# A selective scan's drives and step sizes: repeated by fp32 selection from 32-row tiles, built on GpSimd, in an alternating order on VectorE

## The chip, the cores and the metric

One core of one Trainium2 chip runs the whole program. The metric is device time in microseconds (us): the median of the runs shown. Before the change it is 2536.08 us (2534.12 to 2538.73, three runs). Engines are named as in the profile: PE (TensorE matmul), PEld (its weight loads), DVE (VectorE), ACT (ScalarE), POOL (GpSimd), SP or SPq (SyncE and its DMA queue).

## The reference, cut to what matters

Two layers, each a token mixer and a feed-forward part, over 32 sequences of 256 tokens with 128 features. The change touches only the mixer of the second layer, a selective state-space scan with 256 inner channels and 16 states per channel:

```python
xv = silu(conv1d(x @ W_in) + conv_b)              # 4 taps, 256 channels
ssm = xv @ W_x                                    # dt_raw (8), B (16), C (16)
delta = softplus(dt_raw @ W_dt + b_dt)            # step size
dA  = exp(delta[..., None] * A)                   # decay, per channel and state
dBx = delta[..., None] * B[:, :, None, :] * xv[..., None]     # drive
h_t = dA_t * h_(t-1) + dBx_t                      # recurrence over tokens
y = einsum('bldn,bln->bld', h, C) + xv * D
return y @ W_out
```

Its result is normalized over the 128 features (mean taken out, divided by the standard deviation) and added to the stream, before the last layer part. So any constant that is the same for all 128 features of a token drops out of `y @ W_out`.

## The kernel before, in words

The program runs setup, attention, routing, experts, `scan_layer` and `rotation` one after the other, with a barrier between them. Only `scan_layer` changes, and four casts in `setup` that made its selection matrix.

`scan_layer` takes two sequences at a time (a pair, 512 columns), 16 pairs in all (`PAIRS`). Step k of the program works on five pairs at once: the front of pair k (`a`: load, transpose, convolution, silu, softplus), the middle of pair k-1 (`b`: B and C repeated, step size and u = step size times xv spread out), the states of pair k-2 (`states`), the output of pair k-3 (`o`) and its normalization (`fin`, one step later). The steps 5 to 14 are a hardware loop over two steps. Every engine has its own function (`sp_step`, `pe_step`, `act_step`, `dve_step`, `pool_step`) whose body is a loop over n = 0 to 15, one n for each of 16 groups of states. The order on an engine is the order of the text; engines meet in counting semaphores.

One group n holds 8 channels times 16 states on the 128 partitions, for two channel blocks side by side, so 1024 columns. For each n:
- PE repeats u into PSUM (`u_row`, bank pair `BD[n % 2]`) and the step size (`d_row`, two banks `DL`). `u_row(n)` waits for recurrence n-2 to be over (`n_h`), `d_row` for the decays that read its bank (`n_da`). PE asks for `u_row(n + 2)`, then `d_row(n + 3)`, at every n.
- ACT makes the decay, exp(step size times A), from `DL` (`decays`, L1690), three groups ahead.
- DVE multiplies the repeated u by B in place in PSUM (`drive`, L1796), then runs the recurrence (`scan`, L1805, one scan instruction over 1024 columns), which reads decay and `BD` and writes h.
- POOL multiplies h by C (`product`, L1844), and PE sums over states (`y_quad`, L1595, four matmuls in four 32-column tiles of the array, every second n).

DVE's order before is: recurrence 0, recurrence 1, drive 2, drive 3, recurrence 2, recurrence 3, and so on; the drives stand in twos behind every odd recurrence. Between them stand three other pieces: the statistics of the output (L1817 to L1822) after n = 0, the step size itself (`delta`, L1827) after n = 2 and u (`u_in`, L1831) after n = 3.

The repetition before is a bf16 matmul over 128 rows: step size and u are each cut into three bf16 parts (hi, mid, lo) that add up to the fp32 value. ACT makes hi and mid by casts (L1725, L1738, L1741, L1753), POOL the rests and lo by subtraction (L1856, L1864, L1868, L1871), and SP copies the parts with 24 DMAs a pair (`spread`, L1521) into tiles `d3` and `u3`, where the three parts of 32 channels lie below one another. A 0/1 matrix `sel_u` then picks and adds the three parts in one matmul (L1568, L1581). PE starts on a pair's u and step size when all DMAs have landed (`u_in_sem`, `d_in_sem`).

The other work of PE in a step stands at fixed n: transposes at 0, B and C (`projected`, L1610) at 1 and 2, convolution at 3, 5 and 6 (L1602; four taps for one half at 3), W_x at 8, W_dt at 10 and 11 (L1660), W_out at 13. All are fp32 matmuls; a 512-column fp32 matmul shows as two records.

Of the kernel before, what the change touches and what calls it, by code (L numbers as in the profile page):

```python
# [25 lines left out]
P = 128  # L26
# [38 lines left out]
def program(nc, dram, out):  # L65

    ctx = ExitStack()
    with ctx:
# [12 lines left out]
        def keep(name, shape, dtype=fp32):  # L81
# [10 lines left out]
            sel_u=keep("sel_u", [P, 4, P], bf16),  # L92
# [59 lines left out]
def setup(nc, dram, d, c, banks):  # L152


    with ExitStack() as ctx:
# [71 lines left out]
        def _(dve):  # L227
# [23 lines left out]
            for r in range(4):  # L251
                chain(dve.tensor_copy(c["y_sel"][:, r, 8 * r:8 * r + 8], of_eight[:, :]))
                chain(dve.tensor_copy(c["sel_u"][:, r, :].rearrange("p (n e) -> p n e", e=8),
                                      c["sel_cols"][:, 8 * r:8 * r + 8].unsqueeze(1).to_broadcast([P, NS, 8])))
# [1175 lines left out]
def scan_layer(nc, d, c, psum):  # L1430
# [13 lines left out]
    with ExitStack() as ctx:  # L1444
        s = semaphores(nc, ctx, "scan", """
            cleared_pad x_loaded0 x_loaded1 a_t a_xt a_conv a_xc a_silu a_ssm a_dtr a_dt a_pre a_abs a_exp a_u1 a_log a_back a_lost a_soft
            b_br b_cr b_b b_c b_delta b_u b_dh b_dr b_dm b_dl b_uh b_ur b_um b_ul
            u_in0 u_in1 d_in0 d_in1 v_in0 v_in1
            n_u n_d n_da n_dbx n_h n_hc n_skip n_y n_yt
            w_y2_loaded w_proj w_ob w_st w_mv w_ln w_neg w_rs w_nm w_on w_y3 w_stored""")  # L1450
# [13 lines left out]
        delta = sb("delta", [P, DHV, STEP])  # L1464
        u_in = sb("u_in", [P, DHV, STEP])
        rest = sb("rest", [P, DHV, STEP])
        d_hi, d_mid, d_lo = (sb(f"d_{n}", [P, DHV, STEP], bf16) for n in ("hi", "mid", "lo"))
        u_hi, u_mid, u_lo = (sb(f"u_{n}", [P, DHV, STEP], bf16) for n in ("hi", "mid", "lo"))
        d3 = two("d3", [P, DHV, 4, STEP], bf16)
        u3 = two("u3", [P, DHV, 4, STEP], bf16)  # L1470
# [13 lines left out]
        stats_w = sb("w_stats", [P, TS, 6])  # L1484
        mv_w = sb("w_mean_var", [P, TS, 2])
        ln_w = sb("w_ln", [P, TS])
        rs_w = sb("w_rstd", [P, TS])
        nm_w = sb("w_shift", [P, TS])
        neg_w = sb("w_neg", [P, TS])
        hold = sb("c_hold", [P, 1])  # L1490
# [3 lines left out]
        x_loaded, u_in_sem, d_in_sem, v_in = ([s[f"{n}{i}"] for i in range(2)] for n in ("x_loaded", "u_in", "d_in", "v_in"))  # L1494
# [6 lines left out]
        PARTS = 3 * 4 * 16  # L1501
# [12 lines left out]
        def sp_step(sp, k, half, p, a, b, states, o, fin):  # L1514
# [3 lines left out]
            def spread(dst, src, part, sem):  # L1518

                for st in range(4):  # L1520
                    sp.dma_start(dst[part:part + 32, :, st, :], src[32 * st:32 * st + 32, :, :]).then_inc(sem, 16)  # L1521

# [3 lines left out]
            if b:  # L1526
# [17 lines left out]
            if b:  # L1544
                sp.wait_ge(s["b_dm"], reg(k * 1))
                spread(d3[q], d_mid, 64, d_in_sem[q])
                sp.wait_ge(s["b_dl"], reg(k * 1))
                spread(d3[q], d_lo, 96, d_in_sem[q])
                sp.wait_ge(s["b_um"], reg(k * 1))
                spread(u3[q], u_mid, 64, u_in_sem[q])  # L1550
                sp.wait_ge(s["b_ul"], reg(k * 1))
                spread(u3[q], u_lo, 96, u_in_sem[q])


        def pe_step(pe, k, half, p, a, b, states, o, fin):
# [3 lines left out]
            def u_row(n):  # L1559
# [3 lines left out]
                if n == NS:  # L1563
                    pe.wait_ge(u_in_sem[q], PARTS * (half + p))
# [979 lines left out]
```

## Time and profile before

| | |
|---|---|
| median of the runs shown | 2536.08 us |
| the profiled execution | 2520.99 us, span 2519.2 us |
| mean granted clock of PE | 0.887 |
| PE / PEld busy | 1869.6 us (74%) / 962.0 us (38%) |
| DVE busy | 1759.7 us (70%) |
| ACT busy | 1530.5 us (61%) |
| POOL busy | 1178.2 us (47%) |
| scan: first to last instruction of the block | about 1282 to 2295 us |

A view by windows adds the busy time of every engine in a stretch, with the granted clock. The timeline gives instructions in order of time, equal neighbours merged (`x2` is two instructions; the time beside the start is from the first start to the last end, so it can run over the start of the next). A bracket at the end says how long the engine was idle before, and what released it. The view by lines groups instructions by line, with busy time, mean ns and the idle time before them.

### The profile page before, as it was taken

How to read it: one execution, taken by the hardware profiler on the slowest of the kernel's cores; microseconds unless marked ns; L12 is line 12 of the kernel's file. 1: busy time of each engine (PE TensorE's matmuls, PEld its weight loads, DVE VectorE, ACT ScalarE, POOL GpSimd, SP SyncE). 2: the span in 40 equal slices, each digit the busy share in tenths (PEclk: the TensorE clock that was granted, in tenths of full speed). 3: DMA queues.
4: the chain of work that ended last, by engine and by line, in shares of the span. 5: the costliest groups of instructions: out<-in, count | busy, mean ns of one | idle time of the engine just before them, and what ended most of it. 6: DMA issues, size and time to landing. Idle time of an engine off the chain costs nothing. (4 is left out here: it accounts for less than half of the span.)

```text
span 2519.2 us, 38595 instructions
## 1 busy us (share of the span) xinstructions
PE 1869.6 (74%) x11556; PEld 962.0 (38%) x11637; DVE 1759.7 (70%) x3740; ACT 1530.5 (61%) x2852; POOL 1178.2 (47%) x750
## 2 busy tenths in 40 slices
PE   3587887887787775388737787877788878664997
PEld 0354554454454443387612222222222222212443
DVE  4656566565666523255516999999999999995786
ACT  1576666676666642265526666766666666644876
POOL 1121122222112200266626889899888998971000
PEclk7899999999999876699968999999989998877998
DMA  3010000010000000122112112111111121103332
GB/s 137 13 30 23 23 23 26 23 39 23 22 22 31 18 14 9 50 61 72 47 46 54 46 51 59 46 46 46 46 46 49 47 53 52 47 17 87 95 93 73
DMA packets 129583, 113.66 MB, mean 45 GB/s; under 512 B 14560, under 2 KB 116112, under 8 KB 129056
## 3 DMA queue, kind: packets, MB, share of 16 engines
q1 hardware_dynamic: 122656, 93.71, 13.9%
q0 software_dynamic: 6784, 18.10, 2.2%
q8 instruction: 83, 1.36, 0.2%
q14 instruction: 60, 0.49, 0.1%
HBM read 38.01 MB, written 27.61 MB: 26 GB/s over the span
## 5 line engine op out<-in xcount | busy, mean ns | idle before, releaser
L1844 POOL TENSOR_TENSOR hc<-h,c_rep 128x1024 f32<-128x1024 f32 x256 | 614.0, 2414 | 104.9 <-DVE h L1805 99.0
L1805 DVE TENSOR_TENSOR_SCAN h<-decay,bank 128x1024 f32<-128x1024 f32 x256 | 572.6, 2268 | 0.0
L1690 ACT ACTIVATE decay<-bank,neg_a_r 128x510 f32<-128x510 f32 x512 | 322.8, 683 | 274.8 <-PE bank L1581 243.8
L1796 DVE TENSOR_TENSOR bank<-bank,b_rep 128x1024 f32<-128x1024 f32 x256 | 303.0, 1215 | 47.8 <-PE bank L1568 47.6
L1568 PE MATMUL bank<-u,sel_u 128*128 128x512 bf16 x489 | 165.9, 421 | 205.0 <-DVE h L1805 194.1
L665 ACT ACTIVATE es<-bank 128x384 f32<-128x384 f32 x512 | 210.8, 501 | 124.9 <-PE bank L470 124.9
L1014 POOL DMA_INDIRECT rows_in_dram<-row,idx x64 | 66.4, 1037 | 427.1 <-DVE row L957 412.5
L445 PE MATMUL bank<-xt,w_a 128*128 128x512 f32 x224 | 144.0, 737 | 68.2 <-DVE rot_b L823 31.8
L1568 PEld LDWEIGHTS bank<-u,sel_u 128*128 128x128 bf16 x512 | 33.3, 99 | 381.9 <-DVE h L1805 339.1
L1581 PE MATMUL bank<-d,sel_u 128*128 128x512 bf16 x481 | 168.1, 425 | 4.5 <-ACT decay L1690 1.5
L1595 PE MATMUL bank<-hc,y_sel 128*32 128x512 f32 x1024 | 145.7, 643 | 4.6 <-POOL hc L1844 4.6
L1602 PE MATMUL bank<-xpad,w_conv 128*128 128x512 f32 x256 | 122.5, 612 | 2.9 <-ACT xc L1734 1.4
L484 PE MATMUL bank<-es,v_a 128*32 128x256 f32 x1024 | 87.5, 413 | 39.6 <-DVE o_tok L815 35.1
L2435 POOL DMA_DIRECT2D out_dram<-r_res x16 | 12.1, 759 | 210.4 <-DVE r_res L2306 210.4
L504 PE MATMUL bank<-h_t,w_a 128*128 128x512 f32 x128 | 84.2, 745 | 16.9 <-ACT g L688 13.6
L462 PE MATMUL bank<-q_t,k_m 32*128 32x256 f32 x1024 | 92.8, 432 | 0.0
L994 POOL TENSOR_TENSOR x1b<-x,rows 128x512 f32<-128x512 f32 x16 | 20.2, 1266 | 146.8 <-DVE pneg L854 146.7
L1241 PE MATMUL bank<-w,hid 128*128 x576 | 83.3, 289 | 7.0 <-ACT hid L1341 5.9
L1378 DVE SCALAR_TENSOR_TENSOR o<-bank,xs,xls 128x128 f32<-128x128 f32 x72 | 25.0, 347 | 89.0 <-issue 39.2
L1581 PEld LDWEIGHTS bank<-d,sel_u 128*128 128x128 bf16 x512 | 54.1, 106 | 84.0 <-issue 19.1
L1007 POOL TENSOR_TENSOR mag<-mag,one_up 128x512 f32<-128x512 f32 x16 | 20.6, 1290 | 138.6 <-ACT one_up L728 138.6
L496 PE MATMUL bank<-consts,avs 128*128 128x128 f32 x256 | 42.1, 287 | 57.3 <-ACT avs L671 57.3
(343 smaller groups left out, 4384.4 us busy)
## 6 DMA issues: line engine op xcount, KB each, us to landing
r_tw<-r_o_t SPq DMA_DIRECT2D x96, 128.0 KB, 2.3
xvs<-xv SPq DMA_DIRECT2D x16, 512.0 KB, 3.2
xs<-rows_in_dram SPq DMA_DIRECT2D x72, 68.0 KB
w<-in_w_dram SPq DMA_DIRECT2D x2, 2048.0 KB
x_in<-in_x_dram SPq DMA_DIRECT2D x16, 256.0 KB
xlb_dram<-xl SPq DMA_DIRECT2D x16, 256.0 KB
xlb_m<-xlb_dram SPq DMA_DIRECT2D x16, 256.0 KB
x_m<-in_x_dram SPq DMA_DIRECT2D x16, 256.0 KB
```

What stands on the lines that cost most here:

```text
L445: pe.matmul(bank[:, :], weight, xt[p][:, :], start=True, stop=True).then_inc(sem, 1)
L462: pe.matmul(RING[st][:, 0:T], kk[:, 0:P], qq, start=True, stop=True, tile_position=(32 * st, 0))
L484: pe.matmul(dst[:, col:col + T], v_a[par][:, 2 * b, HS * st + v, :], e[:, 0:T], start=True, stop=True, tile_position=(0, 32 * st))
L665: last = act.activation(es[(n % 2) * HS + st][:, :], RING[st][:, 0:3 * P], ACT.Exp, scale=DH ** -0.5)
L1568: last = pe.matmul(BD[n % 2][:, i * STEP:(i + 1) * STEP], c["sel_u"][:, r, :], u3[p if n < NS else q][:, hf, st + i, :], start=True, stop= ...
L1581: pe.matmul(DL[i], c["sel_u"][:, r, :], d3[p if n < NS else q][:, hf, st + i, :], start=True, stop=True).then_inc(s["n_d"], 1)
L1595: last = pe.matmul(Y[32 * st:32 * st + 32, :], c["y_sel"][:, r, :], hc[(2 * i + st // 2) % 4][:, st % 2, :], start=False, stop=r == 3, til ...
L1602: last = pe.matmul(seq(G), c["w_conv"][:, tap, hf * P:(hf + 1) * P], xpad[:, :, tap:tap + T], start=tap == 0, stop=tap == TAPS - 1)
L1690: act.activation(decay[n % 4][:, i, :, 1:], seq(DL[i])[:, :, 1:], ACT.Exp, scale=c["neg_a_r"][:, hf, g:g + 1]).then_inc(s["n_da"], 1)
L1796: dve.tensor_tensor(pair_of(BD[n % 2]), pair_of(BD[n % 2]), b_rep[p if n < NS else q][:, :].unsqueeze(1).to_broadcast([P, 2, STEP]), ALU.m ...
L1805: dve.tensor_tensor_scan(flat(h[n % 4]), decay[n % 4].rearrange("p i b t -> p (i b t)"), BD[n % 2], 0.0, ALU.mult, ALU.add).then_inc(s["n_ ...
L1844: pool.tensor_tensor(hc[n % 4][:, :, :], h[n % 4][:, :, :], c_rep[p][:, :].unsqueeze(1).to_broadcast([P, 2, STEP]), ALU.mult).then_inc(s[" ...
```

## The change

The bf16 parts go. The selection matmul now takes u and step size as they are, in fp32, from the 32 rows in which the group's channels lie; with `tile_position=(at, 0)` each uses a tile of 32 rows by 128 columns of the array. No copy is needed, so SP's 24 DMAs a pair, ACT's four casts and POOL's four subtractions go, and PE waits for POOL's `b_u` and `b_delta` instead of DMA counts.

Step size and u are made by POOL (behind its products 2 and 5), not DVE. For that, ACT takes max(pre, 0) first (a Relu in place, behind its work at n = 14). Both tiles are doubled.

W_out is centred once at the start of the block: its row means over the features are subtracted, so the output has mean zero and the statistics of DVE go. ACT makes the sum of squares instead, with four Square instructions with an accumulator behind `w_ob` at n = 14, and the logarithm takes `scale=1/D`. The shift (`w_neg`, `w_nm`) goes. POOL's last addition `w_y3` moves from behind product 5 to behind product 7.

DVE alternates: recurrence n, drive n+1, recurrence n+1, drive n+2.

At the block's start DVE no longer clears `d3` and `u3` (four memsets); it makes the selection matrix `sel` (one reduction, four copies) and centres W_out (one reduction, one multiply-add), and PE waits for it (`made`).

```diff
@@ setup
-                chain(dve.tensor_copy(c["sel_u"][:, r, :].rearrange("p (n e) -> p n e", e=8), ...
@@ sp_step
-                since(sp, s["n_u"], reg(k * NS - 2 * NS))
-                since(sp, s["n_d"], reg(k * (2 * NS) - 4 * NS))
-                sp.wait_ge(s["b_dh"], reg(k * 1))
-                spread(d3[q], d_hi, 0, d_in_sem[q])
-                sp.wait_ge(s["b_uh"], reg(k * 1))
-                spread(u3[q], u_hi, 0, u_in_sem[q])
...
@@ pe_step, u_row
-                    pe.wait_ge(u_in_sem[q], PARTS * (half + p))
+                    pe.wait_ge(s["b_u"], k)
                 since(pe, s["n_h"], first + n - 1)
                 hf, r, st = group(n)
                 for i in range(2):
-                    last = pe.matmul(BD[n % 2][:, i * STEP:(i + 1) * STEP], c["sel_u"][:, r, :], u3[p if n < NS else q][:, hf, st + i, :],
-                                     start=True, stop=True)
+                    at = 32 * (st + i)
+                    last = pe.matmul(BD[n % 2][:, i * STEP:(i + 1) * STEP], sel[at:at + 32, r, :], u_in[p if n < NS else q][at:at + 32, hf, :],
+                                     start=True, stop=True, tile_position=(at, 0))
@@ pe_step, d_row
                 for i in range(2):
+                    at = 32 * (st + i)
                     since(pe, s["n_da"], 2 * first + (2 * n + i - 1))
-                    pe.matmul(DL[i], c["sel_u"][:, r, :], d3[p if n < NS else q][:, hf, st + i, :], start=True, stop=True).then_inc(s["n_d"], 1)
+                    pe.matmul(DL[i], sel[at:at + 32, r, :], delta[p if n < NS else q][at:at + 32, hf, :],
+                              start=True, stop=True, tile_position=(at, 0)).then_inc(s["n_d"], 1)
@@ act_step
-                    act.activation(ln_w[:, :], mv_w[:, :, 1], ACT.Ln, bias=EPS).then_inc(s["w_ln"], 1)
-                    act.activation(neg_w[:, :], mv_w[:, :, 0], ACT.Copy, scale=-1.0).then_inc(s["w_neg"], 1)
+                    act.activation(ln_w[:, :], ssq[:, :], ACT.Ln, bias=EPS, scale=1.0 / D).then_inc(s["w_ln"], 1)
...
                     act.activation(one_up[:, :, :], one_up[:, :, :], ACT.Identity, bias=-1.0).then_inc(s["a_back"], 1)
+                    act.activation(pre[:, :, :], pre[:, :, :], ACT.Relu).then_inc(s["a_relu"], 1)
                 if n == 14 and o:
...
                     act.activation(ob.rearrange("p j d -> p (j d)"), G, ACT.Copy).then_inc(s["w_ob"], 1)
+                    act.wait_ge(s["w_ob"], k - 2)
+                    for j in range(TS):
+                        last = act.activation(square[:, j, :], ob[:, j, :], ACT.Square, accum_out=ssq[:, j:j + 1])
+                    last.then_inc(s["w_sq"], 1)
@@ dve_step
                 scan(n)
-                if n % 2:
-                    drive(n + 1)
-                    drive(n + 2)
...
+                drive(n + 1)
@@ pool_step
+                if n == 2 and b:
+                    pool.wait_ge(s["a_soft"], k)
+                    pool.wait_ge(s["a_relu"], k)
+                    since(pool, s["n_d"], 2 * NS * (k - 2))
+                    pool.tensor_tensor(delta[q][:, :, :], pre[:, :, :], log[:, :, :], ALU.add).then_inc(s["b_delta"], 1)
+                elif n == 5 and b:
+                    pool.wait_ge(s["b_delta"], k)
+                    since(pool, s["n_u"], NS * (k - 2))
+                    pool.tensor_tensor(u_in[q][:, :, :], delta[q][:, :, :], xv[q][:, :, :], ALU.mult).then_inc(s["b_u"], 1)
...
@@ start of the block on VectorE
-            for n in range(2):
-                dve.memset(d3[n][32:64, :, :, :], 0.0)
-                dve.memset(u3[n][32:64, :, :, :], 0.0)
...
+            dve.tensor_reduce(row_of[:, :], c["ident"].rearrange("p (g m) -> p m g", g=4), AX.X, ALU.add).then_inc(s["made"], 1)
+            dve.tensor_reduce(w_mean[:, :], w_out, AX.X, ALU.add)
+            dve.wait_ge(s["made"], 1)
+            for r in range(4):
+                last = dve.tensor_copy(sel[:, r, :].rearrange("p (n e) -> p n e", e=8),
+                                       row_of[:, 8 * r:8 * r + 8].unsqueeze(1).to_broadcast([P, NS, 8]))
+            last.then_inc(s["made"], 1)
+            dve.wait_ge(s["made"], 2)
+            dve.scalar_tensor_tensor(w_out, w_mean[:, :].unsqueeze(2).to_broadcast([P, DHV, D]), -1.0 / D, w_out,
+                                     ALU.mult, ALU.add).then_inc(s["made"], 1)
```

## Rows read from the trace of the kernel before

**Rows 1.** Windows, first drive to last recurrence: window, PE, PEld, DVE, ACT, POOL busy, PE clock, DMA.

```profile
1345.00:2277.00 932.00, 724.20 (x2800) 235.47 (x2850) 906.16 (x670) 603.69 (x942) 821.33 (x373) 0.91 0.18 46
```

**Rows 2.** Waits of DVE in the scan: total us, times, longest.

```profile
DVE bank L1796 <- PE bank L1568: 47.6, 23, 22.7
```

**Rows 3.** Timeline of DVE over one pair: start, us, instructions [idle before].

```profile
1641.66 0.85 DVE L1817 BATCH_NORM_STATS2 w_stats<-w_ob 128x6 f32<-128x128 f32 x4
...
1656.35 4.45 DVE L1805 TENSOR_TENSOR_SCAN h<-decay,bank 128x1024 f32<-128x1024 f32 x2
1660.73 2.33 DVE L1796 TENSOR_TENSOR bank<-bank,b_rep 128x1024 f32<-128x1024 f32 x2
1662.97 4.45 DVE L1805 TENSOR_TENSOR_SCAN h<-decay,bank 128x1024 f32<-128x1024 f32 x2
...
1676.89 1.23 DVE L1796 TENSOR_TENSOR bank<-bank,b_rep 128x1024 f32<-128x1024 f32 x1 [1.72 <-PE bank L1568]
...
1700.36 0.85 DVE L1817 BATCH_NORM_STATS2 w_stats<-w_ob 128x6 f32<-128x128 f32 x4
```

**Rows 4.** Timeline of all engines at the head of the scan block.

```profile
1281.82 0.40 SPq L1896 DMA_DIRECT2D g_xn<-yx_dram  x1
...
1282.42 1.76 DVE L1915 MEMSET d<- 32x2048 uint32 x1 [0.46 <-issue]
...
1290.81 1.11 PE L1626 MATMUL bank<-consts,g_xn 128*128 128x128 f32 x4 [42.13 <-DVE decay L1918]
...
1319.94 1.23 DVE L1827 SCALAR_TENSOR_TENSOR delta<-f_pre,f_log 128x1024 f32<-128x1024 f32 x1 [29.18 <-POOL f_log L1877]
...
1321.20 1.23 DVE L1831 TENSOR_TENSOR u_in<-delta,xv 128x1024 f32<-128x1024 f32 x1
...
1338.68 1.12 PE L1660 MATMUL bank<-dtr,w_dt 8*128 8x512 f32 x2 [0.78 <-ACT f_pre L1765]
...
1344.02 1.03 PE L1568 MATMUL bank<-u,sel_u 128*128 128x512 bf16 x2 [3.68 <-DMA u<-u_lo]
...
1345.16 1.23 DVE L1796 TENSOR_TENSOR bank<-bank,b_rep 128x1024 f32<-128x1024 f32 x1 [22.74 <-PE bank L1568]
```

**Rows 5.** Last recurrences, timeline of DVE.

```profile
2272.44 4.45 DVE L1805 TENSOR_TENSOR_SCAN h<-decay,bank 128x1024 f32<-128x1024 f32 x2
```

**Rows 6.** Timeline of PE in attention: four fp32 matmuls in four 32-row tiles.

```profile
308.02 0.71 PE L462 MATMUL bank<-q_t,k_m 32*128 32x256 f32 x8
308.56 0.40 PE L465 MATMUL bank<-q_t,k_m 32*128 32x128 f32 x8
```

**Rows 7.** Timeline of PE around the convolution at n = 3.

```profile
1712.49 1.02 PE L1592 MATMUL bank<-xvs,skip_diag 128*128 128x512 f32 x2
1713.44 1.06 PE L1595 MATMUL bank<-hc,y_sel 128*32 128x512 f32 x8
1714.43 3.70 PE L1602 MATMUL bank<-xpad,w_conv 128*128 128x512 f32 x8
1717.97 0.59 PE L1568 MATMUL bank<-u,sel_u 128*128 128x512 bf16 x2
```

**Rows 8.** Lines of ACT in the scan: busy, mean ns, idle before.

```profile
L1778 ACT ACTIVATE f_one_up<-f_one_up 128x1024 f32<-128x1024 f32 x15 | 15.9, 1058 | 0.5
L1730 ACT ACTIVATE w_on<-w_ob,w_shift,w_rstd 128x128 f32<-128x128 f32 x56 | 22.9, 485 | 0.0
```

**Rows 9.** Lines of POOL in the scan.

```profile
L1844 POOL TENSOR_TENSOR hc<-h,c_rep 128x1024 f32<-128x1024 f32 x255 | 611.7, 2415 | 104.9 <-DVE h L1805 99.0 <-PE bank L1595 5.7
L1856 POOL TENSOR_TENSOR rest<-delta,d_hi 128x1024 f32<-128x1024 f32 x15 | 32.1, 2140 | 0.0
```

**Rows 10.** Median time from issue to landing, last column, DMAs of the page.

```profile
xvs<-xv SPq DMA_DIRECT2D x16, 512.0 KB, 3.2
```

**Rows 11.** Timeline of ACT in the last normalization.

```profile
2286.02 0.60 ACT L1782 ACTIVATE w_ob<-bank 128x512 f32<-128x512 f32 x1 [2.40 <-PE bank L1672]
...
2288.79 1.65 ACT L1730 ACTIVATE w_on<-w_ob,w_shift,w_rstd 128x128 f32<-128x128 f32 x4 [0.38 <-POOL w_shift L1852]
```

More of the change, by code:

```diff
@@ L91, in program @@
             neg_a_r=keep("neg_a_r", [P, DHV, NS]),
-            sel_u=keep("sel_u", [P, 4, P], bf16),
             y_sel=keep("y_sel", [P, 4, 32]),
@@ L1462, in scan_layer @@
         log = sb("f_log", [P, DHV, STEP])
[L1464 to L1470, printed above, removed]
+        delta = two("delta", [P, DHV, STEP])
+        u_in = two("u_in", [P, DHV, STEP])
+        row_of = sb("row_of", [P, 32])
+        sel = sb("sel_rows", [P, 4, P])
+        w_mean = sb("w_out_mean", [P, DHV])
         xvs = two("xvs", [P, DHV, STEP])
@@ L1483, in scan_layer @@
         y3 = sb("w_y3", [P, TS, D])
-        stats_w = sb("w_stats", [P, TS, 6])
-        mv_w = sb("w_mean_var", [P, TS, 2])
+        square = sb("w_square", [P, TS, D])
+        ssq = sb("w_ssq", [P, TS])
         ln_w = sb("w_ln", [P, TS])
         rs_w = sb("w_rstd", [P, TS])
-        nm_w = sb("w_shift", [P, TS])
-        neg_w = sb("w_neg", [P, TS])
-        hold = sb("c_hold", [P, 1])
         BD = [psum[:, 2 * n * 512:(2 * n + 2) * 512] for n in range(2)]
         DL, Y, G = [psum[:, n * 512:(n + 1) * 512] for n in (4, 5)], psum[:, 6 * 512:7 * 512], psum[:, 7 * 512:8 * 512]
-        x_loaded, u_in_sem, d_in_sem, v_in = ([s[f"{n}{i}"] for i in range(2)] for n in ("x_loaded", "u_in", "d_in", "v_in"))
+        x_loaded, v_in = ([s[f"{n}{i}"] for i in range(2)] for n in ("x_loaded", "v_in"))
         seq = lambda t: t.rearrange("p (b t) -> p b t", b=2)
@@ L1720, in act_step @@
                     act.activation(c_rep[q][:, :], G, ACT.Copy).then_inc(s["b_c"], 1)
-                if n == 3 and b:
-                    act.wait_ge(s["b_delta"], k)
-                    since(act, d_in_sem[p], PARTS * half)
-                    act.activation(d_hi[:, :, :], delta[:, :, :], ACT.Copy).then_inc(s["b_dh"], 1)
                 if n == 3 and fin:
-                    act.wait_ge(s["w_nm"], k - 3)
+                    act.wait_ge(s["w_rs"], k - 3)
                     since(act, s["w_y3"], k - 4)
                     for j in range(TS):
-                        last = act.activation(on[:, j, :], ob[:, j, :], ACT.Identity, scale=rs_w[:, j:j + 1], bias=nm_w[:, j:j + 1])
+                        last = act.activation(on[:, j, :], ob[:, j, :], ACT.Identity, scale=rs_w[:, j:j + 1])
                     last.then_inc(s["w_on"], 1)
@@ L1734, in act_step @@
                     act.activation(xc[:, :], G, ACT.Copy).then_inc(s["a_xc"], 1)
-                if n == 4 and b:
-                    act.wait_ge(s["b_u"], k)
-                    since(act, u_in_sem[p], PARTS * half)
-                    act.activation(u_hi[:, :, :], u_in[:, :, :], ACT.Copy).then_inc(s["b_uh"], 1)
-                if n == 5 and b:
-                    act.wait_ge(s["b_dr"], k)
-                    act.activation(d_mid[:, :, :], rest[:, :, :], ACT.Copy).then_inc(s["b_dm"], 1)
                 if n == 7 and a:
@@ L1750, in act_step @@
                     act.preload_act_table_set(EXP_LN)
-                if n == 8 and b:
-                    act.wait_ge(s["b_ur"], k)
-                    act.activation(u_mid[:, :, :], rest[:, :, :], ACT.Copy).then_inc(s["b_um"], 1)
                 if n == 9 and a:
@@ L1902, in _ @@
             pe.wait_ge(s["cleared_pad"], 1)
+            pe.wait_ge(s["made"], 3)
             steps(pe, pe_step)
```

64 lines of the change are left out of this document (6 added, 58 removed).

## The prediction, made before the change was run

> **What bounds the kernel now.** I read the windows first: from the first drive to the last recurrence, 932 us, VectorE is busy 906 us, GpSimd 821, TensorE 724, ScalarE 604 [rows 1]. So VectorE sets the pace of the stretch that the change touches. The waits of VectorE come next: all its idle time there, 47.6 us in 23 waits, is a drive that waits for the repeated u of TensorE; the longest, 22.7, lies ahead of the first drive, so 24.9 us lie in the stretch [rows 2]. The timeline of one pair then shows what VectorE does: two recurrences and two drives from 1656.35 to 1662.97, that is 6.62 us for two groups; an output statistic at the start; and a wait of 1.72 us [rows 3]. A pair lasts from 1641.66 to 1700.36, 58.7 us, of which eight times 6.62 are 53.0 [rows 3]. The rest is statistics, step size, u and waits.
>
> **The stretch, by VectorE alone.** Before, it runs from 1345.16 [rows 4] to 2272.44 + 4.45 = 2276.89 [rows 5]: 931.7 us. Recurrences and drives are 128 x 6.62 = 847.4 of it. The remaining 84.3 less 24.9 of waits is 59.4 us for step size, u and statistics, and all of that leaves VectorE.
>
> What the new order adds: today a recurrence follows a drive that it doesn't depend on, and the two overlap. A recurrence takes (1660.73 - 1656.35) / 2 = 2.19 us from start to start, a drive (1662.97 - 1660.73) / 2 = 1.12 [rows 3]. In the alternating order recurrence n+1 waits for drive n+1, the very instruction in front of it. The nearest row for such a pair is step size and u at the head, same size, the second waiting for the first: 1319.94 to 1321.20, 1.26 us from start to start [rows 4]. So a group costs 2.19 + 1.26 = 3.45 us, not 3.31, and 256 groups 883.2. The extra is 35.8 us. Its bounds: nothing, if the drive keeps its 1.12, and twice as much, because the head's pair writes SBUF and the drive writes PSUM, for which no row has a dependent follower. I take the row.
>
> Balance so far: 931.7 - 883.2 = 48.5 us less, with the 24.9 of old waits taken as gone.
>
> **Does TensorE keep up?** The old waits come from an order in which u for the second drive may only be made once the second recurrence is over, one drive (1.12 us) ahead of its use. In the new order u(n+2) starts after recurrence n and is used after drive n+1 and recurrence n+1, 3.45 us later. So that kind of wait goes; what can be late next is the same matmul, behind a long piece of other work on TensorE's one queue. For its cost: four fp32 matmuls of 256 columns in four row tiles take 308.56 - 308.02 = 0.54 us to the next [rows 6]; eight fp32 records of 512 columns on the whole array take 1717.97 - 1714.43 = 3.54, 0.44 each [rows 7]. So four tiles work at once: two records of 256 columns would be 0.44, and about 0.10 is added for the group. u(n+2) and the step size of n+3 lie in different halves of the four row tiles, so the four matmuls of one n should take 2 x 0.44 + 0.10 = 0.98 us, against about 0.9 for four bf16 matmuls before (two show 0.59 with their tail [rows 7]).
>
> The Trainium skill (TensorEngine Tiling (Array Packing), Key Properties) says that a change of tiling mode drains the engine, which speaks against the change, as it goes into the row mode and out again for every group. The 0.10 agrees with such a drain; 16 or 32 of them a pair would be 1.6 to 3.2 us of TensorE's time, and none of it shows unless a stretch of TensorE decides.
>
> One stretch does, the convolution at n = 3. From the end of recurrence 3: u(5) and d(6) 0.98, skip 1713.44 - 1712.49 = 0.95, y 1714.43 - 1713.44 = 0.99, convolution 3.54, then u(6) and its landing 1.1: 7.6 us [rows 7]. Drive 6 is due after two groups, 6.9. So VectorE waits 0.7 if TensorE came to n = 3 on time. It may come later: ScalarE has a Relu of 1.06 more behind n = 14 and four Squares (128x128 takes 0.49 [rows 8]; with an accumulator not shown, between 0.4 and 0.8), and the decays behind them free the banks that TensorE's next d needs. ScalarE loses four casts of 1.06 a pair, which more than pays in sum, but not at this place. The granted clock is 0.91 on average [rows 1], so about 18% of the stretch is at 1.2 GHz, where TensorE's pieces take twice as long. I take 1.2 us a pair (bounds 0 and 2.4), in the 14 pairs that have a convolution beside states: 17 us.
>
> **GpSimd.** It gives four subtractions of 2.14 and takes two instructions of at most 2.42 [rows 9]: 18 instructions of that size, two more at n = 15 and one of half the size, under 50 us of a pair's 56. Its product n is needed four groups later, so a delay of two instructions is covered; behind step size and u wait only products 3 and 6. Cost nothing. The 24 DMAs a pair and the wait for them lie beside other work and are worth nothing outside the head.
>
> **Head.** VectorE clears four tiles, 1282.42 to TensorE's start at 1290.81 [rows 4]. In its place are two reductions, four copies and one multiply-add on small tiles, and the load of x, issued at 1281.82, must land: a larger load takes 3.2 [rows 10]. TensorE starts at about 1285.3, 5.5 earlier (bounds 3 and 8). The Relu delays pair 1's front by 1.1. At the end of the head, u waits for a DMA of its last part until 1344.02; without it, it follows the matmul of 1338.68 and its 1.12 at 1339.80 [rows 4]: 4.2 earlier, less 0.6 as fp32 is slower. Sum 8 us earlier (bounds 4 and 12).
>
> **Tail.** From the copy of the last output (ends 2286.62) to the scaling at 2288.79 are 2.17 us with statistics [rows 11]; four Squares and two small instructions instead take about the same. Nothing. The four casts gone from setup stand ahead of a longer wait. Nothing.
>
> **Sum.** 48.5 - 17 + 8 = 39.5 us less. Against the profiled execution, 2520.99, that is 2481.5. That execution lies 15.1 under the median of the runs shown; with the same distance, 2536.08 - 39.5 = **2496.6 us**.
>
> **Rivals.**
>
> *TensorE becomes the bound* (slower). If the pair for u and the pair for d don't run side by side, because each d waits on its own semaphore and counts its own, a group costs 1.96, 31.4 a pair. Beside it a pair has y 8 x 0.99, skip 2 x 0.95, eight convolution matmuls 7.1, and about 9.7 for the rest (B and C, W_x, W_dt: eight of 0.88; W_out and transposes 2.6, an estimate from their column count): 26.6. Sum 58, above VectorE's 55.2, and as the queue is in order it also waits at the hand-overs to ScalarE, so about 60 a pair: 960 for the stretch against 931.7, 28 more, less 8 of the head: 2556. It decides from 55 us a pair on TensorE. For it: no row shows such a pair with a semaphore in the middle. Against: the semaphore of d is met a group earlier, and [rows 6] shows full overlap. If nothing overlapped, not even the two matmuls of one u, it would be 83 a pair and about 2930; [rows 6] speaks against it.
>
> *The drive's wait costs double* (no change). PSUM answers later than SBUF: another 36 us, 2533.
>
> *The drive's wait costs nothing.* A drive that keeps 1.12 in front of its dependent recurrence gives 36 us more: 2461. The row of the head, 1.26 against 1.12, speaks against it. The Trainium skill (VectorE: DVE Perf Modes, The DRAIN you can't avoid) has this as its rule: eight copies took the same time with a semaphore after each as with one at the end. The overlap of neighbours in this trace does not agree with it.
>
> **How the numbers follow.** A change under 0.2%, 5 us, can't be told from none. Chances: forecast 0.58, with its own range 2478 to 2516 from the bounds of head and convolution; TensorE bound 0.15; nothing overlaps 0.03; double wait 0.12; free wait 0.07; 0.05 for what I don't see, either way. Faster: 0.57 of the forecast, the free wait, half of the double wait, 0.02: 0.72. Same: 0.08. Slower: 0.20, mostly TensorE. The range goes from the free wait to a little past the double wait, 2461 to 2542; TensorE as the bound is left out.
>
> **What would show it.** Right: recurrence to recurrence 3.45 us, a drive 1.26 ahead of its recurrence, no other VectorE line in the stretch; one wait of drive 6 or so on u in each pair, about 1 us; u and d of one n within about 1 us; first drive about 8 us earlier from the block's start. Wrong: drives that wait on u in most groups, or d's records starting only when u's are over (TensorE bound); a gap over 0.1 us between drive and recurrence (PSUM).

## The result, and the profile after

The change made the kernel slower: 2573.52 us (median of 10 runs, 2562.76 to 2581.81) against 2530.64 of the kernel before beside it (10 runs), a ratio of 1.0168 with a 95% interval of 1.0145 to 1.0191. Forecast were 39.5 us less; it is 43 us more, outside the range.

In its profiled execution (2580.09 us, span 2578.3) the stretch from the first drive to the last recurrence takes 973.0 us, 41.3 more than the 931.7 before [rows 1]. Windows of that stretch (window, its length, busy time of PE, PEld, DVE, ACT, POOL, PE clock, DMA), then the view of waits (total, times, longest):

```profile
1355.30:2328.30 973.00, 852.10 (x3872) 283.44 (x3869) 879.40 (x512) 580.16 (x1007) 753.45 (x329) 0.91 0.06 19
```

```profile
DVE bank L1756 <- PE bank L1537: 67.8, 51, 3.9
```

VectorE has only its 512 recurrences and drives left, but its busy time falls by no more than 27 us, TensorE's rises by 128 at the same granted clock, and the waits for u, 24.9 in the stretch before [rows 2], are 67.8 in this view (the wait of the first drive is another row there).

The timeline of VectorE in one pair shows both losses:

```profile
1674.86 1.23 DVE L1756 TENSOR_TENSOR bank<-bank,b_rep 128x1024 f32<-128x1024 f32 x1 [1.24 <-PE bank L1537]
1676.19 2.29 DVE L1765 TENSOR_TENSOR_SCAN h<-decay,bank 128x1024 f32<-128x1024 f32 x1
1678.39 1.21 DVE L1756 TENSOR_TENSOR bank<-bank,b_rep 128x1024 f32<-128x1024 f32 x1
1679.69 2.29 DVE L1765 TENSOR_TENSOR_SCAN h<-decay,bank 128x1024 f32<-128x1024 f32 x1
1684.60 1.23 DVE L1756 TENSOR_TENSOR bank<-bank,b_rep 128x1024 f32<-128x1024 f32 x1 [2.63 <-PE bank L1537]
```

From drive to recurrence are 1679.69 - 1678.39 = 1.30 us, where neighbours that don't depend on each other had 1.12 [rows 3]; over all 256 groups the median is 1.297, and recurrence to drive 2.204. And drives 4 and 6 of the pair wait 1.24 and 2.63 us. TensorE at the same time, at full granted clock:

```profile
1671.77 1.98 PE L1581 MATMUL bank<-xv,w_bc 128*128 128x512 f32 x4
1673.69 0.70 PE L1537 MATMUL bank<-u_in,sel_rows 32*128 32x512 f32 x2
...
1674.76 1.98 PE L1581 MATMUL bank<-xv,w_bc 128*128 128x512 f32 x4
1676.67 0.70 PE L1537 MATMUL bank<-u_in,sel_rows 32*128 32x512 f32 x2
1676.69 0.70 PE L1551 MATMUL bank<-delta,sel_rows 32*128 32x512 f32 x2
...
1677.74 1.12 PE L1563 MATMUL bank<-xvs,skip_diag 128*128 128x512 f32 x2
1678.80 1.06 PE L1566 MATMUL bank<-hc,y_sel 128*32 128x512 f32 x8
1679.80 3.70 PE L1573 MATMUL bank<-xpad,w_conv 128*128 128x512 f32 x8
1683.43 0.70 PE L1537 MATMUL bank<-u_in,sel_rows 32*128 32x512 f32 x2
```

TensorE isn't idle anywhere here. u(5) might start when recurrence 3 is over, at about 1673.5, and starts at 1676.67, 3.1 us late, behind B, u(4) and C.

B and C alone don't make it late. Timeline of TensorE at the start of this pair, and windows of 1664.00 to 1671.70 with the granted clock as the third number from the end:

```profile
1664.32 2.60 PE L1551 MATMUL bank<-delta,sel_rows 32*128 32x512 f32 x4 [0.45 <-ACT decay L1661]
...
1667.89 1.22 PE L1537 MATMUL bank<-u_in,sel_rows 32*128 32x512 f32 x2
...
1669.91 1.94 PE L1566 MATMUL bank<-hc,y_sel 128*32 128x512 f32 x8
```

```profile
1664.00:1671.70 7.70, 7.38 (x24) 2.18 (x24) 7.30 (x5) 4.07 (x7) 6.96 (x3) 0.56 0.00 0
```

TensorE waits 0.45 us for a decay of ScalarE, which stands there behind the output's copy and the four Squares (1661.81 to 1663.60). Then its granted clock is 0.56, mostly the lower of its two levels, 1.2 GHz: u(3) and the step size beside it take 1669.91 - 1667.89 = 2.02 us instead of 1.07, the sum over states (y) 1671.77 - 1669.91 = 1.86 instead of 1.00. The second pair of the run has no output copy and no Squares ahead of it (and no normalization beside it); there TensorE doesn't wait for a decay, and the granted clock is 0.90 in 1417.20 to 1427.70. Its u(5) on TensorE and its drive 6 on VectorE, timelines:

```profile
1430.01 0.70 PE L1537 MATMUL bank<-u_in,sel_rows 32*128 32x512 f32 x2
```

```profile
1437.93 1.23 DVE L1756 TENSOR_TENSOR bank<-bank,b_rep 128x1024 f32<-128x1024 f32 x1 [0.98 <-PE bank L1537]
```

B and C take 1.98 us each as in the pair above, but u(5) is 0.14 us behind the end of recurrence 3 (1427.66 + 2.21), drive 4 doesn't wait, and drive 6 waits about 1 us. In each of the twelve pairs that follow it, TensorE waits 0.45 to 1.53 us for the decay, the granted clock of the first three groups is 0.71 to 0.84, and drive 6 waits 2.7.

In the pair shown first, from u(4) to u(6) are 1683.43 - 1673.69 = 9.74 us of TensorE's work for two groups, for which VectorE now needs 7.00: the 2.74 over are drive 6's wait of 2.63. u and step size do run side by side, from 1676.67 to the skip at 1677.74, 1.07 us.

Summed by position in the pair (recurrence to next drive, less 2.20), the waits are 73.9 us, 18.9 of them at drive 4 and 36.2 at drive 6; small excesses ahead of recurrences make it 77.5. Head, in the timeline: the load of x is issued at 1300.02 and the first drive comes 55.3 us later, 63.3 before [rows 4]. TensorE waits only for the load now.

```profile
1300.02 0.40 SPq L1826 DMA_DIRECT2D g_xn<-yx_dram  x1
...
1303.62 1.08 PE L1597 MATMUL bank<-consts,g_xn 128*128 128x128 f32 x4 [36.69 <-DMA g_xn<-yx_dram]
...
1355.34 1.23 DVE L1756 TENSOR_TENSOR bank<-bank,b_rep 128x1024 f32<-128x1024 f32 x1 [53.44 <-remote]
```

At the tail, in ScalarE's timeline, the copy of the last output ends at 2337.95 and scaling starts 1.81 us later, 2.17 before [rows 11], with a Square every 0.3 us between; from the last recurrence to the next block are 17.5 us, 18.4 before:

```profile
2337.35 0.60 ACT L1738 ACTIVATE w_ob<-bank 128x512 f32<-128x512 f32 x1 [2.77 <-PE bank L1643]
2337.97 0.31 ACT L1741 ACTIVATE w_square<-w_ob 128x128 f32<-128x128 f32 x1
2338.19 0.19 ACT L1741 ACTIVATION_READ_ACCUMULATOR w_square<-w_ob 128x1 f32 x1
2338.28 0.29 ACT L1741 ACTIVATE w_square<-w_ob 128x128 f32<-128x128 f32 x1
...
2339.76 1.28 ACT L1695 ACTIVATE w_on<-w_ob,w_rstd 128x128 f32<-128x128 f32 x4
```

The block's start itself varies between executions (the first drive lies between 1336 and 1364 in the runs below, whatever was edited), so stretches are compared, and medians for the whole.

### The profile page after: what moved, and what is told of

It reads as the page before. It is cut to its first block and busy times, and to the rows that moved or that the text cites. A ratio compares the mean times of both kernels' runs of the same rounds, so it can differ in the third digit from the quotient of the medians.

```text
span 2578.3 us, 40041 instructions
## 1 busy us (share of the span) xinstructions
PE 2016.7 (78%) x12634; PEld 1019.7 (40%) x12661; DVE 1721.9 (67%) x3563; ACT 1503.0 (58%) x2916; POOL 1106.1 (43%) x702
## 5 line engine op out<-in xcount | busy, mean ns | idle before, releaser
L1783 POOL TENSOR_TENSOR hc<-h,c_rep 128x1024 f32<-128x1024 f32 x256 | 600.4, 2353 | 210.2 <-DVE h L1765 124.5
L1765 DVE TENSOR_TENSOR_SCAN h<-decay,bank 128x1024 f32<-128x1024 f32 x256 | 585.4, 2287 | 25.4 <-DVE bank L1756 3.2
L1551 PE MATMUL bank<-delta,sel_rows 32*128 32x512 f32 x1024 | 379.9, 717 | 18.2 <-ACT decay L1661 18.1
L1537 PE MATMUL bank<-u_in,sel_rows 32*128 32x512 f32 x1024 | 325.9, 699 | 84.2 <-DVE h L1765 83.5
L1756 DVE TENSOR_TENSOR bank<-bank,b_rep 128x1024 f32<-128x1024 f32 x256 | 310.4, 1213 | 121.6 <-PE bank L1537 67.8
L1537 PEld LDWEIGHTS bank<-u_in,sel_rows 32*128 32x128 f32 x1024 | 92.2, 200 | 266.6 <-DVE h L1765 193.5
L1566 PE MATMUL bank<-hc,y_sel 128*32 128x512 f32 x1024 | 156.7, 689 | 4.7 <-POOL hc L1783 4.6
L1551 PEld LDWEIGHTS bank<-delta,sel_rows 32*128 32x128 f32 x1024 | 116.3, 202 | 68.7 <-ACT decay L1661 64.9
L481 PE MATMUL bank<-es,v_a 128*32 128x256 f32 x1024 | 93.2, 438 | 38.9 <-DVE o_tok L812 34.4
L442 PEld LDWEIGHTS bank<-xt,w_a 128*128 128x128 f32 x224 | 43.5, 225 | 106.5 <-DVE rot_b L820 36.1
```

The lines of the kernel that those rows point to most:

```text
L442: pe.matmul(bank[:, :], weight, xt[p][:, :], start=True, stop=True).then_inc(sem, 1)
L481: pe.matmul(dst[:, col:col + T], v_a[par][:, 2 * b, HS * st + v, :], e[:, 0:T], start=True, stop=True, tile_position=(0, 32 * st))
L1537: last = pe.matmul(BD[n % 2][:, i * STEP:(i + 1) * STEP], sel[at:at + 32, r, :], u_in[p if n < NS else q][at:at + 32, hf, :], start=True, ...
L1551: pe.matmul(DL[i], sel[at:at + 32, r, :], delta[p if n < NS else q][at:at + 32, hf, :], start=True, stop=True, tile_position=(at, 0)).then ...
L1566: last = pe.matmul(Y[32 * st:32 * st + 32, :], c["y_sel"][:, r, :], hc[(2 * i + st // 2) % 4][:, st % 2, :], start=False, stop=r == 3, til ...
L1756: dve.tensor_tensor(pair_of(BD[n % 2]), pair_of(BD[n % 2]), b_rep[p if n < NS else q][:, :].unsqueeze(1).to_broadcast([P, 2, STEP]), ALU.m ...
```

## The experiments

Theory 1, formed on this trace: two causes. The alternating order costs about 0.19 us a group. And the work taken off VectorE (statistics behind n = 0, step size behind 2, u behind 3) stood where TensorE has its heaviest part, so VectorE now waits there. Rivals: ScalarE's longer end of the pair (T2), the dearer selection as a whole (T3), the half clock (T4), the row tiles' change of mode (T5). "Waits" are those of drives, by the sum above; where two drives stand together, the second's is its distance from the first less 1.12.

**The new selection in the old order.**

```diff
-                drive(n + 1)
+                if n % 2:
+                    drive(n + 1)
+                    drive(n + 2)
```

> The changed kernel, only with the old order of drives (behind each odd recurrence two drives, so that no instruction of VectorE depends on its neighbour). Theory 1 (two causes: the alternating order costs 0.20 us a group because the recurrence waits for the drive in front of it; and the vanished VectorE work had stood where TensorE is overloaded, groups 1 to 4 of a pair): two groups back to 6.62 from 7.02 us, 51 less; but groups 1 to 4 are set by TensorE and gain nothing, so 38 less at most, and u(n+2) has only 1.1 us in front of its use again, with a slower selection, which gives back 0 to 38. Stretch 935 to 973, time 2535 to 2573, I say 2550. Rival A (the order is free, the 1.31 from drive to recurrence comes from the selection): pace stays at 7.02, time 2573 or more. Rival B (only the order cost): 2522.

2624.21 us, ratio 1.0364 (1.0322 to 1.0407). The pace came back as Theory 1 has it (2.194 from recurrence to recurrence, 1.141 from drive to recurrence), but the waits rose to 179 us and the stretch to 1029.1, far above what Theory 1 gave; rival A had the sign of the time, but not the pace. 142 of the 179 lie at the second drive of a pair of drives. Timelines of TensorE and of VectorE there (W_x and u; two drives):

```profile
1712.97 1.88 PE L1623 MATMUL bank<-xv,w_c 128*8 128x512 f32 x4
1714.78 0.70 PE L1537 MATMUL bank<-u_in,sel_rows 32*128 32x512 f32 x2
```

```profile
1713.75 1.21 DVE L1756 TENSOR_TENSOR bank<-bank,b_rep 128x1024 f32<-128x1024 f32 x1
1715.96 1.23 DVE L1756 TENSOR_TENSOR bank<-bank,b_rep 128x1024 f32<-128x1024 f32 x1 [0.99 <-PE bank L1537]
```

The second u has one drive, 1.1 us, and itself takes about 1.0. It just fits where TensorE is free (drives 7 and 15 wait under 1 us each, summed over all pairs); W_x, W_dt or a tap in front of it makes it late. So with this selection the alternating order is worth 56 us (1029.1 to 973.0, at a granted clock of 0.86 and 0.91), and it is part of the price of fp32.

**The old selection in the alternating order.**

```diff
-                if n % 2:
-                    drive(n + 1)
-                    drive(n + 2)
+                drive(n + 1)
```

> The kernel before with the alternating order alone; selection, statistics, step size and u as they were. Theory 1: drive to recurrence 1.30 instead of 1.12, two groups 7.0 instead of 6.62: 51 more, less the old waits of up to 24.9: stretch 958 to 983, time 2557 to 2582, I say 2565. The waits of drives nearly vanish since VectorE's own work stands beside TensorE's heaviest part. Rival A (order free): 2506 to 2531. Rival C (waits stay because TensorE is late whatever the order): 2580.

2579.59 us, ratio 1.0201 (1.0167 to 1.0235), stretch 980.0, 48 more. This one line alone costs as much as the whole change. Drive to recurrence is 1.296 where VectorE has nothing between, so 256 groups cost 49 more; the waits fall from 28.6 before to 1.8. What takes back the gain on the waits was not foreseen: step size and u on VectorE are now slow. Timeline of VectorE:

```profile
1670.40 2.57 DVE L1825 SCALAR_TENSOR_TENSOR delta<-f_pre,f_log 128x1024 f32<-128x1024 f32 x1
1672.89 2.27 DVE L1805 TENSOR_TENSOR_SCAN h<-decay,bank 128x1024 f32<-128x1024 f32 x1
1675.09 1.20 DVE L1796 TENSOR_TENSOR bank<-bank,b_rep 128x1024 f32<-128x1024 f32 x1
1676.20 2.49 DVE L1829 TENSOR_TENSOR u_in<-delta,xv 128x1024 f32<-128x1024 f32 x1
```

At the head they took 1.23 [rows 4], with GpSimd idle. Their means go from 1352 and 1362 ns in the kernel before to 2488 and 2401, 35 us in 16 pairs. The runs with drives into SBUF, below, point to the reason.

**The work spread on TensorE, and the same with the old order.** Of the first convolution one tap stays at n = 3, three go to n = 4, the second goes to n = 6 and 7, W_x to 9, W_dt to 11 and 12, and ScalarE's copies follow.

```diff
-                    conv(0, (0, 1, 2, 3))
+                    conv(0, (0,))
+                elif n == 4 and a:
+                    conv(0, (1, 2, 3))
```

> The changed kernel with the same work of TensorE spread: of the first half's convolution one tap behind n = 3 and three behind n = 4, the second half's behind n = 6 and 7, W_x, dtr, W_dt and the copies that follow one group later. Nothing is left out. Theory 1: the waits of drives 4 and 6 (55 us of about 75) fall to under 15, stretch 973 to about 925, time 2520 to 2535. Rival T2 (ScalarE's longer end of the pair delays the decays and with them TensorE): drive 4's waits (18.9) stay, D6 falls in part, time 2540 to 2560. Rival T3 (the fp32 selection is too dear for TensorE as a whole): the waits move to other drives and keep their sum of about 70, time 2565 to 2575.

> The changed kernel with both: the old order of drives and the spread work of TensorE. Theory 1: 847 for recurrences and drives plus 25 to 55 of waits, stretch 872 to 902, time 2470 to 2500, faster than both kernels. Rival T3 (TensorE as a whole): the pair stays at 60 us, time 2550 or more.

2557.81 us, ratio 1.0135 (1.0088 to 1.0182), and 2655.92, 1.0505 (1.0443 to 1.0568). Both missed. In the first, drive 6's waits go from 36.2 to 2.2 as expected, drive 4 keeps 15.7, and 36.8 new ones stand at drive 12; the sum is 70.9. They lie behind W_x in its new place, in the pair shown at the lower clock (granted 0.50 from 1677.5 to 1681). Timelines of TensorE and VectorE:

```profile
1679.97 3.51 PE L1625 MATMUL bank<-xv,w_c 128*8 128x512 f32 x4
```

```profile
1684.59 1.23 DVE L1758 TENSOR_TENSOR bank<-bank,b_rep 128x1024 f32<-128x1024 f32 x1 [3.56 <-PE bank L1537]
```

That speaks for T3 as I had put it: the sum moved and stayed. That drive 4 keeps its waits is what T2 said, and the lower clock has a part at drive 12, as W_x takes 1.88 us at the higher one, in the first run's rows above. With the old order on top, W_x and the taps stand again in front of a second u (drive 9 alone 64.7 us), and the stretch is 1061.5.

**Step size and u on VectorE again**, all else as changed.

```diff
                 scan(n)
                 drive(n + 1)
+                if n == 2 and b:
...
+                    dve.tensor_tensor(delta[q][:, :, :], pre[:, :, :], log[:, :, :], ALU.add).then_inc(s["b_delta"], 1)
+                if n == 3 and b:
...
+                    dve.tensor_tensor(u_in[q][:, :, :], delta[q][:, :, :], xv[q][:, :, :], ALU.mult).then_inc(s["b_u"], 1)
```

> The changed kernel with step size and u made by VectorE again (one add behind drive 3, one product behind drive 4), all else as changed. About 2.2 us each in this order, 66 us in 15 pairs if nothing hides them. Theory 1 (at the start of a pair TensorE has as much work as VectorE has time, so VectorE waits there for whatever it is freed of): the waits of drives fall from 74 to about 15, the stretch grows by 5 to 15, time 2575 to 2590. Rival T4 (the waits come from the half clock or from ScalarE's end of the pair, not from the lost cover): the waits stay, time 2620 to 2640.

2567.29 us, ratio 1.0158 (1.0126 to 1.019), no slower than the changed kernel; stretch 976.1, 3.1 more. VectorE is busy 48 us longer, and the waits are 28.5 instead of 73.9. So moving these two to GpSimd bought nothing: there VectorE waits for TensorE or works, at the same pace. Its windows and its view of waits (the changed kernel's are above):

```profile
1339.40:2315.50 976.10, 844.22 (x3871) 278.95 (x3868) 927.67 (x542) 579.40 (x1007) 694.26 (x300) 0.91 0.06 19
```

```profile
DVE bank L1756 <- PE bank L1537: 23.7, 38, 2.6
```

**One bf16 part in the row tiles.**

```diff
-        delta = two("delta", [P, DHV, STEP])
+        delta = two("delta", [P, DHV, STEP], bf16)
```

(u and the selection likewise.)

> The changed kernel with step size, u and selection stored as one bf16 part, the matmuls in the same row tiles (the lower parts of the two are left out). Theory 1: TensorE's work of a group falls by about 0.5 us, so the six groups at a pair's start fall from 21 to 18 us; waits under 15 in all, 256 groups at 3.51 stay, stretch about 910, time 2500 to 2515. Rival T4 (half clock): TensorE is idle more often, the clock falls more often, 35 or more of the 74 stay, time 2535 or more. Rival T5 (row tiles as such drain TensorE at each change of mode): u and d of one group stay over 0.8 us and the waits over 50.

2517.5 us, ratio 0.9955 (0.9934 to 0.9977), stretch 923.5, waits 24.3. Windows of the stretch:

```profile
1346.80:2270.30 923.50, 697.53 (x2852) 210.09 (x2852) 876.12 (x512) 574.99 (x1003) 749.58 (x330) 0.77 0.06 20
```

TensorE is 155 us less busy although its clock is much lower, 0.77, and two thirds of the waits go. T4 falls as the only cause, and T5 too: at full clock u and step size of a group are through in 0.33 us. At the pairs' start the clock is still low (0.68 over the first three groups of most pairs) and TensorE waits up to 2.6 us for the decay, yet the waits are small: with a short selection TensorE catches up. It missed the expected time by a few us, as drive 6 keeps 19.6. T3 and Theory 1 are one here: what counts is TensorE's sum at the pair's start, at the clock that it has there, and the fp32 selection is in it six times.

**TensorE kept busy.** W_x, W_dt and W_out are made twice.

```diff
-                    for hf in range(DHV):
+                    for hf in 2 * tuple(range(DHV)):
```

> The changed kernel with the matmuls of W_x, W_dt and W_out made twice (same result), about 5.4 us more of TensorE's work a pair, all behind n = 8 to 13, where no drive waits. Theory 1: those groups have the room, nothing changes, or up to 10 us more; time 2570 to 2585. Rival T4 (the clock falls because TensorE is idle there and the half clock then meets the pair's start): the granted clock in the stretch rises from 0.91 to 0.95 or more, the waits fall by 15 or more, time 2560 or less.

2605.89 us, ratio 1.0292 (1.0248 to 1.0336). The clock rises to 0.93, half of what T4 asked, and the waits rise to 94.6 (19.0 of them now at drive 0). The clock rises at the pairs' end, where the 8.0 us that drive 14 waited are gone; at a pair's start it stays low (0.74 in 1675.20 to 1685.70), and TensorE waits 1.88 us for the decay there. So the run doesn't test T4 where most of the waits are. Theory 1's "those groups have the room" was wrong. The extra 58 us of TensorE cost 21.

```profile
1363.70:2358.00 994.30, 909.82 (x4223) 327.47 (x4220) 881.90 (x512) 579.29 (x1002) 754.28 (x330) 0.93 0.06 19
```

**Drives into SBUF, one group further ahead.** This was to take away the dependence and give TensorE reserve at once.

```diff
-                since(pe, s["n_h"], first + n - 1)
+                since(pe, s["n_dbx"], first + n - 1)
...
-                dve.tensor_tensor(pair_of(BD[n % 2]), pair_of(BD[n % 2]),
+                dve.tensor_tensor(pair_of(drv[n % 4][:, :]), pair_of(BD[n % 2]),
...
-                drive(n + 1)
+                drive(n + 2)
```

> The changed kernel with drives that write to SBUF (four buffers) instead of back to PSUM: TensorE may make u(n+2) once drive n is over, not recurrence n, and VectorE makes drive n+2 behind recurrence n, so that no neighbour depends on the other. Nothing is left out. Theory 1 (two causes: dependence costs 0.19 us a group, and TensorE's clump meets too little reserve): 256 x 3.31 = 847 and waits under 40, stretch 855 to 890, time 2460 to 2490, faster than both kernels. Rival T6 (TensorE as a whole is the bound: busy 852 of 973 in the changed kernel, in order and in part at half clock): stretch 920 to 950, time 2525 to 2550. Rival T7 (a drive that writes SBUF is no faster before an independent neighbour): 3.5 a group, 2510.

2860.9 us, ratio 1.1317 (1.1279 to 1.1354), far from all forecasts. Drive to recurrence is 1.116, so the dependence is gone; but the recurrence takes 3.2 us instead of 2.2, and GpSimd's product 3.76 on average instead of 2.35. The recurrence now has both its sources in SBUF. Whether GpSimd is the cause was tested by cutting its product to 64 columns, which leaves the rest out of the outputs:

```diff
-                pool.tensor_tensor(hc[n % 4][:, :, :], h[n % 4][:, :, :], ...
+                pool.tensor_tensor(hc[n % 4][:, :, 0:32], h[n % 4][:, :, 0:32], ...
```

> The changed kernel with drives into SBUF (the run that came out at 2861), but with GpSimd's product of state and C cut from 1024 to 64 columns (the rest of it is left out, so the outputs lack that part). Theory 8 (a recurrence that reads both sources from SBUF and GpSimd slow each other down): the recurrence goes back from 3.2 to 2.2 us and a group to about 3.3, the stretch is 860 to 930 as far as TensorE keeps up, time 2470 to 2540. Rival (a recurrence from SBUF is slow by itself): 3.2 stays, a group 4.3, time over 2700.

2539.29 us (one run; the kernel before 2532.40 beside it), stretch 951.4. Timelines of VectorE with the whole product, and then of VectorE and of GpSimd without most of it:

```profile
1699.53 1.19 DVE L1757 TENSOR_TENSOR drv<-bank,b_rep 128x1024 f32<-128x1024 f32 x1
1700.65 3.27 DVE L1766 TENSOR_TENSOR_SCAN h<-decay,drv 128x1024 f32<-128x1024 f32 x1
```

```profile
1707.88 2.27 DVE L1766 TENSOR_TENSOR_SCAN h<-decay,drv 128x1024 f32<-128x1024 f32 x1
1710.07 1.19 DVE L1757 TENSOR_TENSOR drv<-bank,b_rep 128x1024 f32<-128x1024 f32 x1
1711.19 3.81 DVE L1766 TENSOR_TENSOR_SCAN h<-decay,drv 128x1024 f32<-128x1024 f32 x1
```

```profile
1710.51 2.35 POOL L1806 TENSOR_TENSOR f_mag<-f_mag,f_one_up 128x1024 f32<-128x1024 f32 x1
1712.93 4.22 POOL L1808 TENSOR_TENSOR f_log<-f_log,f_mag 128x1024 f32<-128x1024 f32 x1
```

The recurrence is back at 2.27 (2.20 to the next start), 1.115 behind its drive, 3.31 a group; it is slow where one of GpSimd's long instructions runs (all 73 recurrences over 2.5 us overlap one, and 3 of the 183 others). So the two slow each other down, and a recurrence from SBUF is not slow by itself. The Trainium skill (SBUF — State Buffer, Who interferes with whom) has this as a rule: a VectorE instruction with two SBUF inputs contends with a GpSimd instruction that reads SBUF, one with a single SBUF input, outside the two-port modes, doesn't; these runs agree: the recurrence from SBUF takes 3.27 beside the product and 2.27 without it, and with its drive in PSUM 2.29 beside it.

**Two edits on the kernel before**, to use what was found: W_x one group later (n = 9, W_dt and copies after it), out of the way of the second u at drive 11; and the centred weights with the Squares alone.

```diff
-                elif n == 8 and a:
+                elif n == 9 and a:
```

> The kernel before with one thing moved: W_x on TensorE from n = 8 to n = 9, and dtr, W_dt and their copies on ScalarE one group later. Of the 27 us of waits in its stretch, drive 11 has 23. Theory 1: in the old order u of an odd group has only the 1.1 us of one drive in reserve, and at n = 8 W_x (2 to 2.6 us) stands right in front of u(11); behind n = 9 it stands where the next u has 4.4 us. Waits under 8, time 16 to 20 us less: 2507 to 2514 against 2529. Rival (TensorE as a whole is late): the wait moves to drive 13 and the time stays within 5 us.

> The kernel before with the centred output weights and the four Squares on ScalarE alone, no statistics on VectorE; order, selection, step size and u as before. The statistics are 1.26 us in 13 pairs, 16.4. If VectorE's time is what counts, 16 less: 2513. Theory 1 (they stand at a pair's start, where TensorE catches up): part comes back as waits of drives 1 to 5, 5 to 12 less: 2517 to 2524. Rival T2 (the Squares delay the decays at the end of the pair): 0 to 10 more.

> The two edits before this one together, on the kernel before. Theory 1: they touch different drives, so their gains add: 21 to 32 less, 2497 to 2508, faster than both kernels. Rival: a pair's end and start share one reserve of TensorE, and together they give no more than the better one, 2510.

W_x later: 2522.93 us, ratio 0.9969 (0.9945 to 0.9993). Drive 11's waits fall from 23.1 to 1.3, but 6.5 at drive 12 and 6.4 at drive 15 are new, with the granted clock of the stretch at 0.87; the stretch gains 8.9 us and the median 6.2, where 16 to 20 were expected. Centred: 2521.24, ratio 0.9971 (0.9944 to 0.9998), stretch 926.1, 5.7 less. The size is what Theory 1 said, the reason isn't: the waits stay (28.6 before and after), and 11 of the 16.4 us go into step size, whose mean rises from 1352 to 2036 ns. It meets a product of GpSimd in both kernels: before, in most pairs, it starts ahead of the product, takes 1.20 us, and the product takes 3.24; now it starts behind. Both: **2503.37 us, ratio 0.9897 (0.9865 to 0.9929)**, faster than both kernels. Its waits in the stretch are 10.1. Its windows, and its view of waits, which counts idle time alone and where 21.0 of the 27.1 lie ahead of the first drive:

```profile
1344.50:2251.50 907.00, 724.50 (x2852) 234.65 (x2849) 900.46 (x542) 618.38 (x1051) 820.29 (x360) 0.92 0.18 47
```

```profile
DVE bank L1799 <- PE bank L1565: 27.1, 16, 21.0
```

**One bf16 part in the old order.** The edits of the first and the bf16 run together.

> The changed kernel with one bf16 part in the row tiles (the lower parts of step size, u and selection are left out) and the old order of drives. Theory 1: the old order costs the fp32 selection 1 us in every second group only because u takes 1.04 us there, as long as the drive in front; at about 0.3 us it is ready in time, 847 for recurrences and drives and 15 to 35 of waits: stretch 862 to 885, time 2455 to 2480. Rival T5 (row tiles or their change of mode make u late): second drives still wait about 1 us, stretch 930 or more, time 2525 or more.

2503.09 us, ratio 0.9914 (0.9883 to 0.9945), stretch 905.4, slower than expected. The median from drive to drive is 1.116 (2.127 with fp32), so a short u is ready in time; 45 of its 57 us of waits are at drives 3, 5 and 11, behind pieces longer than the reserve, at a clock of 0.79.

## Why the prediction was wrong, step by step

| term | predicted | measured |
|---|---|---|
| 256 groups in the alternating order | +35.8 | +48.9 (3.501 a group) |
| step size, u, statistics off VectorE | -59.4 | -59.4 |
| waits: old ones gone, new ones | -24.9 + 17 | -24.9 + 77.5 |
| head | -8 | -8.0 |
| tail | 0 | -1.0 |
| sum | -39.5 | +33 |

The second row and the old waits are the prediction's own split of 84.3 us; only their sum is measured. The sum of the measured terms is 10 us short of the medians' 43. The two profiled executions are 59.1 apart, 18.2 of it ahead of the block and 8.6 behind it; these parts differ by up to 19 and 13 us between the runs here, whatever was edited, so where the 10 go is open.

- **The waits, 60 us, are the step that failed.** The prediction worked out one stretch of TensorE, the convolution, "if TensorE came to n = 3 on time", got 0.7 us, and took 1.2 a pair. The pieces it used were right; the condition wasn't. TensorE comes 3.1 us late. At a pair's start it waits for ScalarE's decay and then runs at the lower clock, the two risks that the prediction named and put 0.5 us on; B and C at n = 1 and 2, each about 2 us on top of u and step size, leave it no room to catch up. 0.7 + 3.1 is the 1.24 + 2.63 that drives 4 and 6 wait. In the one pair with a convolution where TensorE comes on time, the second, drive 6 waits 1.07 us against 1.2 predicted. The three pieces of VectorE's own, 3.7 us a pair, had stood as TensorE's cover there; the prediction counted them as gain and did not ask what they cover, though it did that for the waits it removed. The run with step size and u back on VectorE shows it for two of the three: 48 us of work for 3.1 us of time.
- **The alternating order** was seen as a cost with the right cause, but 13 us too small: the head's pair, 1.26, also depends, but the drive's is 1.297 (and the recurrence 2.204 instead of 2.19). The rival "costs double" would have been 71.6 and is further off. The rival "the wait costs nothing" is out: 1.296 and 1.297 in two kernels against 1.116 and 1.13 between independent neighbours. The eight copies of the Trainium skill (VectorE: DVE Perf Modes, The DRAIN you can't avoid) took the same time with a semaphore after each as with one at the end; a drive and its recurrence here do not agree with that, by 0.17 to 0.18 us.
- **u and step size side by side**: right, 1.07 us for 0.98. So the rival "TensorE becomes the bound" did not come by its mechanism, but what it says is nearest to the result: at the pair's start TensorE sets the pace, and 852 us of 973 leave it little elsewhere.
- **GpSimd at nothing, head and tail**: right. A Square with its accumulator read comes every 0.30 us, under the 0.4 to 0.8 assumed.
- How TensorE's 3.1 us divide between ScalarE's later decay (T2) and the lower clock (T4) stays open: no run took the Squares out of the changed kernel, and none kept the clock up at the pairs' start. u(3) and y at the lower clock cost 0.95 + 0.86 us in the pair shown, an estimate from its rows.
- The forecast's own range, 2478 to 2516, is 2476 to 2517 by the bounds that it names; nothing hangs on that.

## What to carry to other kernels

Before work is taken off the engine that sets the pace, look at what it stands beside: add up the next engine's queue over several steps, not the longest piece alone, and count the relief only as far as that engine can follow. Start the queue where the step starts, with the waits and the clock that the engine has there. Two neighbours that don't depend on each other can be worth more than an order with more reserve, and how long an input takes to make decides which order is affordable. Test an order with the old parts too; here one changed line cost as much as the whole change.

## What the runs showed of the hardware

- A drive whose result the next instruction reads costs 1.297 us to that instruction, 1.116 to 1.131 when the next reads something else.
- VectorE instructions with two SBUF sources slow down beside GpSimd: a recurrence 2.27 to 3.27, step size 1.23 to 2.57, while a drive beside the whole product keeps 1.19. With the drive's result in PSUM the recurrence stays at 2.2. When the step size starts first, it keeps 1.20, and GpSimd's product takes 3.24 instead of 2.35 (the kernel before).
- Four fp32 matmuls of 512 columns in four 32-row tiles take 1.07 us, and two in two tiles about as long (1.13 with their tail, in the first run of the new selection in the old order): side by side they cost nothing more, but a lone u is no faster.
